# The first feed-forward product as three products of rounded halves

### What does this kernel compute?

```python
def ffn_layer(x, g, bln, W1, b1, W2, b2):
    mu = x.mean(-1, keepdims=True)
    var = ((x - mu) ** 2).mean(-1, keepdims=True)
    xn = (x - mu) / jnp.sqrt(var + 1e-05) * g + bln
    hg = xn @ W1 + b1
    a, gate = jnp.split(hg, 2, -1)
    return a * jax.nn.gelu(gate, approximate=False) @ W2 + b2
for i in range(DEPTH):
    x = attn_layer(shift_tokens(x), Wqkv[i], q_scale[i], k_scale[i], Wo[i]) + x
    x = ffn_layer(shift_tokens(x), ln_g[i], ln_b[i], W1[i], b1[i], W2[i], b2[i]) + x
```

### Which lines change?

The normalised input and W1 are each kept as a high part, rounded to float32r, and the low rest. A product in float32 becomes three float32r products summed in PSUM. ScalarE rounds W1 once a layer, GpSimd takes the rest, and VectorE makes both parts of the input each turn. The factor -0.5 of the inverse deviation moves into the refinement. Three buffers become parts of others that are unused at that time. The declarations of the new tensors and semaphores are left out here.

```diff
@@ -177,11 +179,13 @@
         inv_sum = sb("inv_sum", [P, 2, 4])
         exps = sb("exps", [P, 2, 4, KT])
         probs = sb("probs", [P, 4, 4, KT])
-        start_place = sb("start_place", [P, 2 * TOKENS])
+        start_place = v_tokens[:, 0, :]
         attn_T = sb("attn_T", [P, PAIRS, TOKENS])
-        mid = sb("mid", [P, TOKENS])
+        mid = q_buf[:, 3 * PAIRS * P:3 * PAIRS * P + TOKENS]
         ff_in = sb("ff_in", [P, TOKENS])
-        ff_std = sb("ff_std", [P, TOKENS])
+        ff_std = q_buf[:, 3 * PAIRS * P + TOKENS:4 * PAIRS * P]
+        ff_high = sb("ff_high", [P, TOKENS], F32R)
+        ff_low = sb("ff_low", [P, TOKENS], F32R)
         gate_sb = sb("gate_sb", [HID_MAX, 3, TOKENS])
 
         ps = ctx.enter_context(nc.psum_tensor("ps", [P, 8, 512], F32))
@@ -610,6 +616,12 @@
                 if nominal < TURNS - BATCHES:
                     split_low(wqkv_piece(it, n), n, PIECES + 2 * it + n)
 
+            def w1_low_part(layer):
+
+                pool.wait_ge(w1_high_ready, layer + 1)
+                pool.tensor_tensor(w1_low[:, :], w1_sb[:, :], w1_high[:, :].bitcast(F32), ALU.subtract
+                                   ).then_inc(w1_low_ready, 1)
+
             def even_slot(it, nominal, u, s, K):
 
                 normed_probs(it, nominal, u, s, K)
@@ -626,6 +638,8 @@
                     next_weights_low(it, nominal, 0)
                 if (u, s) == (2, 3):
                     next_weights_low(it, nominal, 1)
+                if (u, s) == (3, 3) and nominal < TURNS and nominal % BATCHES == 1:
+                    w1_low_part(nominal // BATCHES)
                 inverse_norms(it, nominal, u, s, 2)
                 if (u, s) == (1, 3):
                     next_tables(it, nominal)
@@ -839,6 +853,11 @@
                 act.wait_ge(log_var_ready, t + 1)
                 act.activation(ff_std[:, :], ff_std[:, :], ACT.Exp, scale=-0.5).then_inc(std_seed_ready, 1)
 
+            def w1_high_part(layer):
+
+                act.wait_ge(ff_w_in, FF_LOADS * (layer + 1))
+                act.copy(w1_high[:, :], w1_sb[:, :]).then_inc(w1_high_ready, 1)
+
             def even_slot(it, nominal, u, s, K, t1, t2):
 
                 if t2 is not None and (u, s) == (1, 0):
@@ -858,6 +877,8 @@
                     std_seed(t1)
                 square_chunk(it, nominal, u, s, K)
                 seed_norms(it, nominal, u, s)
+                if (u, s) == (3, 2) and nominal < TURNS and nominal % BATCHES == 1:
+                    w1_high_part(nominal // BATCHES)
 
             def odd_slot(it, nominal, u, s, K, t1, t2):
 
@@ -1089,10 +1110,10 @@
                     dve.scalar_tensor_tensor(ff, ff, LN_EPS, ff_std[:, :], ALU.add, ALU.mult).then_inc(var_seeded, 1)
                 if step == 1:
                     dve.wait_ge(var_seeded, t + 1)
-                    dve.tensor_tensor(ff, ff, ff_std[:, :], ALU.mult).then_inc(var_reseeded, 1)
+                    dve.scalar_tensor_tensor(ff, ff, -0.5, ff_std[:, :], ALU.mult, ALU.mult).then_inc(var_reseeded, 1)
                 if step == 2:
                     dve.wait_ge(var_reseeded, t + 1)
-                    dve.scalar_tensor_tensor(ff, ff, -3.0, ff_std[:, :], ALU.add, ALU.mult).then_inc(inv_std_ready, 1)
+                    dve.scalar_tensor_tensor(ff, ff, 1.5, ff_std[:, :], ALU.add, ALU.mult).then_inc(inv_std_ready, 1)
 
             def scaled_input(t):
 
@@ -1104,7 +1125,10 @@
             def normed_input(t):
 
                 dve.wait_ge(scaled_ready, t + 1)
-                dve.tensor_scalar(ff_in[:, :], ff, -0.5, ln_b_sb[:, 0:1], ALU.mult, ALU.add).then_inc(ff_norm_ready, 1)
+                dve.tensor_scalar(ff_high[:, :], ff, ln_b_sb[:, 0:1], None, ALU.add).then_inc(ff_high_ready, 1)
+                dve.wait_ge(ff_high_ready, t + 1)
+                dve.scalar_tensor_tensor(ff_low[:, :], ff, ln_b_sb[:, 0:1], ff_high[:, :].bitcast(F32), ALU.add,
+                                         ALU.subtract).then_inc(ff_norm_ready, 1)
 
             def block_output(t):
 
@@ -1495,8 +1519,11 @@
                 pe.wait_ge(ff_norm_ready, t + 1)
                 pe.wait_ge(ff_w_in, FF_LOADS * (t // BATCHES + 1))
                 after(pe, left, count)
-                nc.tensor.matmul(ps[0:m, bank, :], w1_sb[:, col:col + m], ff_in[:, :], start=True, stop=True
-                                 ).then_inc(ready, 1)
+                pe.wait_ge(w1_low_ready, t // BATCHES + 1)
+                for n, (x_part, w_part) in enumerate(((ff_low, w1_high), (ff_high, w1_low), (ff_high, w1_high))):
+                    last = nc.tensor.matmul(ps[0:m, bank, :], w_part[:, col:col + m], x_part[:, :], start=(n == 0),
+                                            stop=(n == 2))
+                last.then_inc(ready, 1)
 
             def tail(b):
```

More of the change, by code:

```diff
@@ L145, in build @@
         w1_sb = sb("w1_sb", [P, 2 * HIDDEN])
+        w1_high = sb("w1_high", [P, 2 * HIDDEN], F32R)
+        w1_low = sb("w1_low", [P, 2 * HIDDEN], F32R)
         w2_sb = sb("w2_sb", [HID_MAX, 3, DIM])
@@ L212, in build @@
         tail_pe, tail_dve = sem("tail_pe"), sem("tail_dve")
+        w1_high_ready, w1_low_ready, ff_high_ready = (
+            sem(n) for n in ("w1_high_ready", "w1_low_ready", "ff_high_ready"))
         tables_ready, high_ready, shifted_ready = sem("tables_ready"), sem("high_ready"), sem("shifted_ready")
```

### What did one profiled run look like?

The page is one execution under the profiler, slowest core; times in us unless marked ns, Lnnn a source line. Parts: engine busy times, 40 slices in busy tenths (PEclk is TensorE's granted clock), DMA queues, the critical chain, the costliest instruction groups (busy, mean ns, idle before and its releaser), DMA issues.

```text
span 1805.5 us, 79745 instructions
## 1 busy us (share of the span) xinstructions
PE 1620.9 (90%) x30164; PEld 1134.0 (63%) x30164; DVE 1487.9 (82%) x3447; ACT 1432.4 (79%) x5315; POOL 946.8 (52%) x1841
## 2 busy tenths in 40 slices
PE   5689989999899899898998998998999989989986
PEld 5566666666666666566666666666666666666652
DVE  8788888887888888789889888888788888798863
ACT  3498887887878878788789789788798887787871
POOL 2365645645455456366465555564564554555530
PEclk9699999999999999999999999999999999999998
DMA  4022222222222222222222222222222222212210
GB/s 117 25 74 63 60 51 62 58 65 64 54 62 52 56 73 58 61 53 60 63 51 70 73 53 56 62 59 63 63 62 59 53 49 64 62 49 54 51 47 24
DMA packets 205149, 106.30 MB, mean 59 GB/s; under 512 B 33894, under 2 KB 202340, under 8 KB 204772
## 3 DMA queue, kind: packets, MB, share of 16 engines
q1 hardware_dynamic: 202660, 100.14, 22.1%
q10 hardware_dynamic: 2112, 1.05, 0.2%
HBM read 18.38 MB, written 1.05 MB: 11 GB/s over the span
## 4 chain that ended last, share of the span: by engine, by line
PE 50%; ACT 24%; DVE 10%; issue 9%; SPq 4%; DMA 1%; POOL 1%; ACTq 0%; DVEq 0%; POOLq 0%
PE ps L1444 12%; ACT exps L780 11%; PE ps L1456 8%; PE ps L1301 7%; PE ps L1332 5%; PE ps L1379 4%; PE ps L1475 3%; PE ps L1366 3%; PE ps L1498 3%; PE ps L1292 2%; ACT attn_T L819 2%; DVE neg_max L1006 2%; ACT L754 2%; PE ps L1464 2%; ACT k_T L770 1%
## 5 line engine op out<-in xcount | busy, mean ns | idle before, releaser
L780 ACT ACTIVATE exps<-ps,neg_max 128x64 f32<-128x64 f32 x1536 | 466.2, 328 | 117.7 <-DVE neg_max L1006 116.0
L575 POOL TENSOR_TENSOR probs<-exps,inv_sum 128x256 f32<-128x256 f32 x384 | 236.7, 617 | 601.4 <-DVE inv_sum L1012 599.0
L590 POOL TENSOR_TENSOR rotated<-rotated,twice_inv_norm 128x512 f32<-128x512 f32 x384 | 400.4, 1043 | 28.1 <-POOL twice_inv_norm L566 0.4
L780 ACT ACTIVATION_READ_ACCUMULATOR exps<-ps,neg_max 128x1 f32 x1536 | 336.9, 219 | 0.0
L1444 PE MATMUL ps<-wqkv_high,shifted_low 128*128 128x512 f32 x576 | 287.0, 498 | 8.0 <-DVE rotated L1067 6.3
L1029 DVE TENSOR_TENSOR sin_part<-ps,rot 128x256 f32<-128x256 f32 x768 | 286.7, 415 | 7.1 <-ACT squares L828 5.0
L1058 DVE TENSOR_TENSOR ps<-ps,rot 128x512 f32<-128x512 f32 x384 | 266.4, 694 | 2.3 <-issue 0.4
L1067 DVE TENSOR_TENSOR rotated<-ps,sin_part 128x512 f32<-128x512 f32 x384 | 261.3, 680 | 0.5 <-issue 0.3
L1038 DVE TENSOR_REDUCE norm<-squares 128x8 f32<-128x512 f32 x384 | 259.5, 676 | 0.0
L828 ACT ACTIVATE squares<-ps 128x512 f32<-128x512 f32 x384 | 241.4, 629 | 20.9 <-PE ps L1444 20.7
L1332 PE MATMUL ps<-q_buf,v_moved 64*64 64x32 f32 x9216 | 216.8, 221 | 40.3 <-ACT exps L780 30.5
(11 more groups left out here) (156 smaller groups left out, 2924.7 us busy)
## 6 DMA issues: line engine op xcount, KB each, us to landing
v_moved<-v_tokens SPq DMA_DIRECT2D x768, 64.0 KB, 2.1
v_moved<-v_tokens SPq DMA_DIRECT2D x764, 32.0 KB, 1.9
wqkv_raw<-in_L_ffn_Wqkv_dram SPq DMA_DIRECT2D x48, 192.0 KB, 2.6
wo_sb<-in_L_ffn_Wo_dram SPq DMA_DIRECT2D x6, 512.0 KB, 4.7
shifted<-stream SPq DMA_DIRECT2D x24, 128.0 KB, 2.7
shifted<-stream SPq DMA_DIRECT2D x24, 127.8 KB, 2.9
w_sb<-in_L_ffn_W_dram SPq DMA_DIRECT2D x6, 341.0 KB
x_tok<-in_x_dram ACTq DMA_DIRECT2D x4, 256.0 KB, 5.2
```

The costliest lines, as they stand in the source:

```text
L590: pool.tensor_tensor(rotated[:, cs, :].rearrange("p (h d) -> p h d", h=8), rotated[:, cs, :].rearrange("p (h d) -> p h d", h=8), twice_inv ...
L780: last = act.activation(exps[:, s % 2, j, :], ps[:, scores_bank(s), j * KT:(j + 1) * KT], ACT.Exp, bias=neg_max[:, s % 2, j:j + 1], accum_ ...
```

### How long did it take before?

| | |
|---|---|
| median of 3 runs | 1806.85 us (1806.44 to 1810.99) |
| profiled execution, its own time | 1807.32 us |
| span of the profile | 1805.5 us |
| TensorE matmul, busy | 1620.9 us (90%) |
| VectorE, busy | 1487.9 us (82%) |
| ScalarE, busy | 1432.4 us (79%) |
| GpSimd, busy | 946.8 us (52%) |
| chain that ended last, by engine | PE 50%, ACT 24%, DVE 10%, issue 9%, SPq 4% |
| mean granted TensorE clock | 0.981 |

### Faster or slower?

New time over old: 1.006, so slower.

The changed kernel took 1819.28 us (median of 6 runs, 1815.01 to 1822.62) against 1807.73 us for the kernel before (6 runs): the ratio is 1.006 with a 95% interval of 1.0042 to 1.0078, which is 7.6 to 14.1 us slower, 11.5 us by the medians. In a second set of runs, on the chip that also ran the first four experiments, it was 1.0056 (1.0036 to 1.0076) of the kernel before.

The account below looks back on a forecast made before the run. TensorE is 90% busy but leads the chain for half the span; the change acts mostly where VectorE and ScalarE hold it. +0.44 us over 24 turns, +10.5 us, plus W1 splits, less a third: +7 us, 1814 us, range 1797 to 1824.

Parts of the forecast that it names:

- A product would shrink from 0.86 to 0.70 us: On TensorE, three float32r products replace one float32 product; each gives back about 0.16 us, 144 of them 23 us.
- Three of the six products stand on the chain: In the turn read, two gate products and the last linear one; the other three run under ScalarE and save nothing.
- two gate products are swallowed: The score maximum coming some 0.6 us later also swallows what the two gate products on the chain save.
- the last linear one gives back 0.16 us a turn: Behind ScalarE's 15 us on the chain TensorE leads again, and the last linear product gives back 0.16 us.
- The second pass costs 0.7 us of VectorE: Making the input in two dependent VectorE passes instead of one of 0.74 us adds an estimated 0.7 us a turn.
- 0.1 us of slack leaves a delay of 0.6 us: VectorE had 0.1 us to spare before the next score maximum, at 895.58 us, which should come some 0.6 us later.
- Net +0.44 us a turn, +10.5 us: Delay of the score maximum less the linear product's saving: +0.44 us a turn, over 24 turns +10.5 us.
- less a third: A third taken off the sum, since turns need not all be aligned like the one read, giving +7 us.
- The splits of W1 cost 0.5 us each at most: Six splits of W1, falling where the two engines have gaps, estimated at 0.5 us each at most.
- The strongest way to the other side: Other turns TensorE-bound in gate slots, pass hidden, six products shortened: 1784 us, with half 1795; chance of faster 0.22.

Follow-up runs that it names:

- the first four experiments: Against the changed kernel: float32 products with both passes, 1823.18 us; second pass in first turn only, 1802.12; float32 products, pass in slot (0, 3), 1804.16; unaltered, 1816.93.

### Why was the prediction right on the whole, and where a step of it was not?

The forecast was 1814 us with 1797 to 1824 us, 7 us or 0.4% slower; measured were 1819.28 us, 11.5 us more than before. (A turn is one of the 24 steps of the kernel, with 16 slots from (0, 0) to (3, 3); a quiet turn is one of 16 away from a layer change.) The main cause of the measured outcome is the second pass of VectorE over the feed-forward input, in slot (0, 0), where VectorE sets the pace: a quiet turn, from one score maximum to the same one of the next turn, grew from 69.82 to 70.67 us. With that pass alone and the old float32 product the kernel took 14.1 us more (7.6 to 20.4) and these turns 70.63 us; with the three products and without the pass it took 3.4 us less (1.3 to 5.8) and the turns 69.98 us. Together that is 10.7 us.

*A product would shrink from 0.86 to 0.70 us.* Right within 0.07 us: in the changed kernel three float32r products take 0.69 us behind another float32r product (901.61 to 902.30 us) and 0.77 us behind a transposition, so that the saving is 0.09 to 0.17 us. The Trainium skill (FP8 and Floating Point Precision, "TensorE Precision Notes") gives a true float32 product four passes through the array; 0.86 us against the 0.23 us of one float32r product, a factor of 3.7, agrees.

*Three of the six products stand on the chain; two gate products are swallowed, and the last linear one gives back 0.16 us a turn.* This is the step that failed. The chain of waits of the kernel before named the linear product, but a second path of nearly the same length ran beside it, through the score maximum and the exponentials on ScalarE. In the changed kernel TensorE is done early and waits 0.22 us for ScalarE behind that product, and the two score products around it are 6.89 us apart as against 6.88 us. The run with a single float32r product of the rounded halves, 0.5 to 0.6 us shorter than the old one, confirms it: what came early in slot (1, 0) came back as late in slot (1, 1), no turn got shorter, and the turns even grew by 1.74 us because the clock fell. The one place where the saving is seen to come through is the last turn, which runs alone: 0.85 us for two gate products at the lower clock. With the products alone the quiet turns did not shorten (69.98 us as against 69.82 us).

*The second pass costs 0.7 us of VectorE, and 0.1 us of slack leaves a delay of 0.6 us.* The pass was sized well, 0.77 us with its wait, the delay too small: it was 0.79 us (median), in every turn that has such a pass in front of it. The 0.1 us, in front of the maximum of slot (0, 2), was no slack: that maximum waits for TensorE, and the same gap is there after the change (896.81 to 896.95 us). TensorE had by then been made late by VectorE, for after the change it waited for the exponentials that need the late maximum of slot (0, 0):

```profile
891.96 0.43 PE L1356 MATMUL ps<-q_buf,v_moved 64*64 64x32 f32 x16 [0.69 <-ACT exps L794]
```

That the place makes the price is shown by the run with a pass of 1.27 us put into slot (0, 3), where VectorE stood idle: it took 0.9998 of the time before (0.9984 to 1.0012).

*Net +0.44 us a turn, +10.5 us, less a third.* Both errors went the same way, so a turn cost 0.85 us and not 0.44 us; 24 such turns would be 20 us. The third that was taken off had a wrong reason, too: the turns are aligned alike, as the delay is there in all 23 that have the pass. The measured 11.5 us is less than 20 us for a reason that the forecast did not have, and that it came near is in part luck. In the profiled executions (7.7 us apart) the 16 quiet turns took 14.1 us more, the five turns behind a layer change, which hang on a late transfer and on the clock, 7.1 us less, and all the rest 0.7 us more. These five sum to 370.7 us before, 363.6 and 365.8 us in two executions of the changed kernel, 364.9 us with the products alone, 372.5 us with the pass alone, 370.6 us with two extra passes. But they sum to 366.3 us with the old float32 products and the pass in slot (0, 3), and to 371.0 us with a single float32r product, so it is not shown that shorter products shorten them. Each is one execution, and they scatter by 9 us: what made these turns shorter stays open.

*The splits of W1 cost 0.5 us each at most.* They cost nothing that can be measured: the two take 0.75 us on ScalarE and 1.65 us on GpSimd, six times each, no engine waited for them, and the run with the pass in slot (0, 3), which has both, is at 0.9998 (0.9984 to 1.0012). That run also has the moved buffers and the changed refinement, so these cost nothing that can be measured either.

*The strongest way to the other side, that all six products are on the chain and the pass is hidden, 23 us faster,* is refuted by the run with the products alone: 3.4 us less, not 23 us.

### What carries over to other kernels?

Trading work of one engine for work of another is priced by place, not by sums of busy time: here 21.9 us less of the busiest engine shortened no quiet turn, and a pass of 0.77 us on the less busy engine cost 0.79 us a turn in one slot and nothing in another three slots later. A ruler of one instruction that returns at every step and the medians of its intervals show this in two traces, where totals that wander by 10 us hide it (1800.11 to 1815.53 us in 23 executions of the kernel before). An entry in the chain of waits is worth its time only down to the next path that runs beside it, and a gap of 0.1 us in front of a wait is no slack if the one waited for is late by the same engine.

### What did the runs show of the hardware that was not expected?

Less matmul work made the kernel slower. With a single float32r product of 0.23 to 0.33 us in place of one in float32 of 0.86 us, TensorE idled 1.28 and 0.46 us in one stretch of each turn where it had idled 0.41 us, the granted clock fell to 1.2 GHz right behind it for 6.8 us in 20 turns, and the kernel took 25.5 us more, at a mean granted clock of 0.942. With three float32r products (0.984, median of 7 executions) the clock was as with the float32 products (0.983, 23 executions).

A VectorE instruction with two tensor inputs of 128x512 took 0.75 us with one input in PSUM and one in SBUF. The extra pass in slot (0, 3), with both in SBUF, took 1.35 us in 22 of 24 turns. In the last turn, when GpSimd had no more work, it took 0.74 us:

```profile
1785.59 0.74 DVE L1132 SCALAR_TENSOR_TENSOR ff_low<-q_buf,ln_b_sb,ff_in 128x512 fp32r<-128x512 f32 x1
```

In the turn with the pass at 891.90 us, which took 1.35 us, a GpSimd instruction ran from 891.66 to 892.70 us, over its first 0.80 us, and so it is in all 22. In the turn before the last a GpSimd instruction lay over 0.47 us of the pass, and it took 1.01 us. The Trainium skill (VectorE: DVE Perf Modes, "Two Vector instructions with no wait between them") says that an instruction with two SBUF tensor inputs reads the second through an interface shared with GpSimd; the three durations agree with that, but no run here took GpSimd's work away in a turn that has it.
